# An attention and feed-forward layer: V in parts, the first normalisation on ScalarE, the last slots reordered

**Profiler page.** The page is one execution under the profiler, slowest core; times in us unless marked ns, Lnnn a source line. Parts: engine busy times, 40 slices in busy tenths (PEclk is TensorE's granted clock), DMA queues, the critical chain, the costliest instruction groups (busy, mean ns, idle before and its releaser), DMA issues.

```text
span 1084.3 us, 15004 instructions
## 1 busy us (share of the span) xinstructions
PE 1048.5 (97%) x5014; PEld 885.5 (82%) x5014; DVE 767.1 (71%) x2125; ACT 465.1 (43%) x1098; POOL 367.5 (34%) x256
## 2 busy tenths in 40 slices
PE   8799999999999999999999998799999999999997
PEld 7588888788888888888887887678888888888885
DVE  5576767788888888888888988775665355445656
ACT  6365455556555555565555453332222222222220
POOL 4246323333444334334434333551152033123101
PEclk9899999999999999999999999899999999999999
DMA  7677675756665665665473443511021011011022
GB/s 258 222 241 261 183 253 179 239 180 200 192 199 175 174 199 185 202 190 165 158 224 117 148 141 122 150 50 39 1 69 49 1 43 48 27 31 48 11 78 78
DMA packets 94846, 149.90 MB, mean 138 GB/s; under 512 B 8240, under 2 KB 59440, under 8 KB 94768
## 3 DMA queue, kind: packets, MB, share of 16 engines
q1 hardware_dynamic: 87856, 136.34, 40.2%
q10 hardware_dynamic: 6912, 12.59, 3.8%
HBM read 94.37 MB, written 54.53 MB: 137 GB/s over the span
## 4 chain that ended last, share of the span: by engine, by line
PE 85%; DVE 4%; ACT 3%; POOL 2%; DMA 2%; issue 2%; SPq 1%; POOLq 0%; ACTq 0%; DVEq 0%
PE ps L1205 64%; PE ps L1423 10%; PE ps L1241 10%; POOL wd_lo L551 1%; ACT probs L763 1%; SPq L397 1%; PE ps L1338 1%; DMA aside<-turned 1%; DMA raw<-in_w_q 1%; DVE resid_late L906 0%; DVE probs L1024 0%; DVE turned L1000 0%; DMA v_aside<-stage 0%; PE ps L1308 0%; DVE mid_lo L842 0%
## 5 line engine op out<-in xcount | busy, mean ns | idle before, releaser
L573 POOL TENSOR_TENSOR pt_lo<-pt_lo,pt_hi 128x512 fp32r<-128x512 f32 (+1 forms) x128 | 200.2, 1585 | 281.5 <-ACT pt_hi L714 280.6
L763 ACT ACTIVATE probs<-probs,negmax 128x128 f32<-128x128 f32 (+3 forms) x256 | 140.9, 552 | 204.6 <-DVE negmax L1029 204.6
L594 POOL TENSOR_SCALAR raw<-fraw,nthr 128x512 f32<-128x512 f32 x48 | 85.1, 1777 | 199.3 <-DVE wk_hi L923 78.4
L1205 PE MATMUL ps<-xt_hi,wa_lo 128*128 128x512 f32 x384 | 150.8, 393 | 0.0
L1205 PE MATMUL ps<-xt_lo,wa_hi 128*128 128x512 f32 x384 | 150.8, 393 | 0.0
L1205 PE MATMUL ps<-xt_hi,wa_hi 128*128 128x512 f32 x384 | 150.5, 392 | 0.0
L1000 DVE STREAM_TRANSPOSE turned<-probs 128x256 f32<-128x256 f32 (+1 forms) x384 | 137.5, 384 | 5.3 <-DMA aside<-turned 3.1
L1241 PE MATMUL ps<-pt_hi,vals 128*128 128x512 f32 (+3 forms) x512 | 123.8, 315 | 0.0
L1205 PE MATMUL ps<-wd_hi,mid_hi 128*128 128x512 f32 x256 | 102.3, 400 | 8.5 <-DVE resid_late L870 6.2
L1024 DVE CUSTOM_DVE_ANT_0 probs<-ps,mask 128x256 f32<-128x256 f32 (+2 forms) x192 | 102.3, 551 | 1.8 <-PE ps L1205 0.9
L746 ACT ACTIVATE probs<-ps,scales 128x512 f32<-128x512 f32 x64 | 44.2, 690 | 135.0 <-PE ps L1205 135.0
(11 more groups left out here) (136 smaller groups left out, 2164.6 us busy)
## 6 DMA issues: line engine op xcount, KB each, us to landing
aside<-turned SPq DMA_DIRECT2D x64, 640.0 KB, 3.0
pt_lo<-aside SPq DMA_DIRECT2D x256, 160.0 KB, 3.1
v_aside<-stage SPq DMA_DIRECT2D x16, 512.0 KB, 4.7
vals<-v_aside SPq DMA_DIRECT2D x16, 512.0 KB, 5.7
resid<-in_x_t SPq DMA_DIRECT2D x16, 256.0 KB, 4.9
raw<-in_w_q SPq DMA_DIRECT2D x16, 256.0 KB, 4.4
fraw<-in_w_up ACTq DMA_DIRECT2D x16, 256.0 KB, 3.1
raw<-in_w_dense SPq DMA_DIRECT2D x16, 256.0 KB, 5.2
```

The source lines that it names most:

```text
L573: nc.gpsimd.tensor_tensor(to, to.bitcast(F32), in_quarters(pt_hi[:, :], lo, hi).bitcast(F32), ALU.subtract).then_inc(pt_split, 1)
L594: nc.gpsimd.tensor_scalar(below[m % len(below)], fraw[:, m % FRAW, :], nthr[:, which:which + 1], None, ALU.is_lt).then_inc(below_done, 1)
L763: nc.scalar.activation(t, t, ACT.Exp, bias=negmax[:, n % 2, i:i + 1], scale=SCALE, accum_out=rowsum[:, n % 2, i:i + 1]).then_inc(exp_done, 1)
L1205: last = mm(bank_ap, w, v, start=n == 0, stop=n == len(terms) - 1)
```

**Timings so far.**

| what | value |
|---|---|
| time, median of three | 1084.51 us |
| the profiled execution: its own time, its span | 1086.06 us, 1084.3 us |
| busy PE / DVE / ACT / POOL | 97% / 71% / 43% / 34% |
| 0 to 40 us: PE busy, granted clock | 33.78 us, 1.00 |
| 40 to 190 us: PE busy, granted clock | 144.68 us of 150, 0.98 |
| 640 to 692 us | 48.62 us of 52, 0.97 |
| 692 to 745 us | 44.55 us of 53, 0.90 |
| 745 to 1060 us | 314.98 us of 315, 1.00 |
| one 128x512 matmul of the projections, mean | 0.393 us |

**Reference program.**

```python
# x: (4, 512, 512); 4 groups of 4 heads, 128 wide; D_EXPERT = 2048
q = einsum('bsh,he->bse', x, w_q).reshape(b, sq, GROUPS, HPG, KVC)
k, v = split(einsum('bsh,he->bse', x, w_kv), 2, axis=-1)      # 4 groups of 128 each
probs = softmax(where(causal, q @ k * KVC ** -0.5, -inf))
attn = einsum('bse,eh->bsh', ctx(probs, v), w_dense)
x = layernorm(x + attn)
wu, wg, wd = (ternary_quant(w) for w in (W_up, W_gate, W_down))  # clip(round(w / mean|w|), -1, 1) * mean|w|
hidden = silu(x @ wu.T) * (x @ wg.T)
return layernorm(x + hidden @ wd.T)
```

**Change tried.** The last x loads move behind the first turn. The stores of V's tiles are issued right behind a head's `aside` transfer, ahead of its turned loads, and V is fetched in four transfers of 128 KB, spread over slots. VectorE frees the late tile behind the mask and the maximum of a slot, not ahead of them. In groups 1 to 3 two of the four dense weights are split a slot earlier. The normalisation behind attention is done by ScalarE as an Identity with a scale and a bias, for which GpSimd makes two more small operations per batch. The transposes of batch 0's x1 become turns in slots 12 to 14, the compares and ternary weights are spread over slots 9 to 14, the first up and gate product stands in slot 15 ahead of the last two projection tiles, and the order behind slot 15 is another.

```diff
...
-        x1_slots = {12: 0, 13: 1, 14: 2, 15: 3}
-        stats_slots = {7: (0, (0, 1)), 9: (0, (2, 3)), 15: (1, (0, 1))}
-        aggregate_slots = {9: 0}
-        norm_slots = {10: (0, (0, 1)), 11: (0, (2, 3))}
-        tern_slots = {14: (0, 1), 15: (2, 3)}
+        stats_slots = {8: (0, 1), 9: (2, 3)}
+        aggregate_slot = 9
+        norm_slots = {10: (0, 1), 11: (2, 3)}
+        gap_tern = {10: 0, 11: 1}
+        end_tern = {13: 2, 14: 3}
+        below_slots = {9: 0, 10: 1, 12: 2, 13: 3}
...
+        for kt_, s, at in ((0, 12, behind), (1, 13, amid), (2, 13, behind), (3, 14, behind)):
+            at[(G - 1) * N + s].append(("x", 0, kt_))
...
-            return {5: (0, 1, 2, 3)} if g else {4: (0, 1), 5: (2, 3)}
+            return {5: (2, 3)} if g else {4: (0, 1), 5: (2, 3)}
+        def end_of(g):
+            return {4: (0, 1)} if g else {}
...
-            sp.wait_ge(x_split_pool, KT)
-            for piece in x_pieces[3 * KT:]:
-                load_first(piece)
...
-            def fetch_v(k):
+            def fetch_v(k, t):
                 g, b = divmod(k, B)
                 if g == 0:
-                    for t in range(QT):
-                        sp.wait_ge(v_sent[b][t], 16)
+                    sp.wait_ge(v_sent[b][t], 16)
                 if k >= 2:
                     sp.wait_ge(ctx_ready, START + (k - 1) * HPG)
-                sp.dma_start(vals[:, k % 2, :, :].rearrange("p l (t c) -> p (l t) c", t=QT).bitcast(F32),
-                             v_aside[b].rearrange("p l t c -> p (l t) c")[:, :, g * P:(g + 1) * P]).then_inc(
-                                 v_landed[k % 2], 16)
+                sp.dma_start(vals[:, k % 2, :, t * P:(t + 1) * P].bitcast(F32),
+                             v_aside[b][:, :, t, g * P:(g + 1) * P]).then_inc(v_landed[k % 2], 16)
...
-                for p in amid[head]:
+                for p in soon[head]:
                     keep_v(p)
...
-            tern_loads = {14: (3, 4), 15: (5, 6)}
+            tern_loads = {11: (3,), 12: (4,), 14: (5,), 15: (6,)}
...
-            fetches = {0: 1, 1: HPG, 2: 2 * HPG, 3: 3 * HPG + 1} | {k: k * HPG - 2 for k in range(B, G * B)}
-            fetch_at = {s: k for k, s in fetches.items()}
+            early_fetches = {1: ((0, 0), (0, 1), (0, 2), (0, 3)), 3 * HPG + 1: ((3, 3),)}
+            fetches = {4: ((1, 0), (1, 1)), 5: ((1, 2), (1, 3)), 7: ((2, 0), (2, 1)), 8: ((2, 2), (2, 3)),
+                       11: ((3, 0), (3, 1)), 12: ((3, 2),)}
+            fetches |= {k * HPG - 3 + t: ((k, t),) for k in range(B, G * B) for t in range(QT)}
...
-                    if head in (1, 3 * HPG + 1):
-                        fetch_v(fetch_at[head])
+                    for k, t in early_fetches.get(head, ()):
+                        fetch_v(k, t)
...
                     turn(head, head // 2, n % 2)
-                    for p in behind[head][:-1]:
-                        keep_v(p)
-                    if head in fetch_at and head not in (1, 3 * HPG + 1):
-                        fetch_v(fetch_at[head])
+                    if n == 0:
+                        if g < 1:
+                            sp.wait_ge(x_split_pool, KT)
+                            for piece in x_pieces[3 * KT:]:
+                                load_first(piece)
+                    for k, t in fetches.get(head, ()):
+                        fetch_v(k, t)
...
                 one_over_std(slice(0, QT), (batches + 1) * QT, batches)
+                if batches < B:
+                    nc.gpsimd.tensor_scalar(shift[:], mv[:, :, 0], -1.0, None, ALU.mult).then_inc(negated, 1)
+                    pool.wait_ge(negated, batches + 1)
+                    pool.wait_ge(rstd_done, batches + 1)
+                    nc.gpsimd.tensor_tensor(shift[:], shift[:], rstd[:], ALU.mult).then_inc(shift_done, 1)
...
+                    if g > G - 2:
+                        below_early(n)
...
+                    for m in end_of(g).get(n, ()):
+                        weight(current[m], "loop", g, g * PER_G + NW_FIRST + m + 1)
                     if g > G - 2:
-                        early_ffn(n)
+                        if n == aggregate_slot:
+                            batch_one_over_std(0)
+            batch_one_over_std(1)
             for m in (4, 5):
                 compare_below(m % 2, 0, m, m)
-            batch_one_over_std(1)
...
+            def end_high(g, n):
+                if n in end_of(g):
+                    act.wait_ge(turn_ready, turn_of["out", g * B - 1, QT - 1] + 1)
+                    for m in end_of(g)[n]:
+                        weight_high(current[m], g)
+            def turn_high(p):
                 kind, b, t = p
+                if kind == "x":
+                    act.wait_ge(turn_ready, turn_of[p] + 1)
+                    copy(xt_hi[:, t, b * S:(b + 1) * S], turn_bank(p)).then_inc(x1t_hi, 1)
...
+            def normalise(b, tiles=range(QT)):
+                act.wait_ge(shift_done, b + 1)
+                for t in tiles:
+                    r = resid_of(b)[:, t, :]
+                    nc.scalar.activation(r, r, ACT.Identity, bias=shift[:, t:t + 1],
+                                         scale=rstd[:, t:t + 1]).then_inc(ln_done, 1)
...
+                    if g > G - 2:
+                        if n in norm_slots:
+                            normalise(0, norm_slots[n])
...
             act.wait_ge(turn_done, G * N)
+            silu(0, 0)
+            normalise(1)
             ctx_evacuate(G * N - 2, B - 1, HPG - 2)
-            pt_high(G * N // 2 - 1, 1)
-            silu(0, 0)
             hidden_high(0, 0)
             silu(0, 1)
+            pt_high(G * N // 2 - 1, 1)
             hidden_high(0, 1)
             for m in (KT, KT + 1):
                 x1_high(m)
             silu(0, 2)
             ctx_evacuate(G * N - 1, B - 1, HPG - 1)
             hidden_high(0, 2)
+            normalise(2)
             silu(0, 3)
...
+                elif kind == "x":
+                    dve.wait_ge(x1t_hi, t + 1)
+                    at = slice(k * S, (k + 1) * S)
+                    done = low(xt_lo[:, t, at], turn_bank(p), xt_hi[:, t, at])
...
+            def gap_ffn(n):
+                if n == HPG:
+                    ffn_scales()
+                if n in stats_slots:
+                    dve.wait_ge(turn_freed, START + turn_of["out", (G - 1) * B, stats_slots[n][-1]] + 1)
+                    batch_stats(0, stats_slots[n])
+                if n == aggregate_slot:
+                    batch_aggregate(0)
+                if n in gap_tern:
+                    first_ternary(gap_tern[n])
...
+                if n in end_tern:
+                    first_ternary(end_tern[n])
...
-                    for p in late[head]:
-                        free_bank(p)
                     dve.wait_ge(scores_ready, head * 3 + 1)
                     first = probs[:, S_SBUF[0]:S_SBUF[0] + P]
...
+                    for p in late[head]:
+                        free_bank(p)
+                    if g > G - 2:
+                        gap_ffn(n)
                     reciprocal(head, par, 0)
...
-            free_bank(late[G * N][0])
-            batch_stats(1, (2, 3))
+            batch_stats(1)
             batch_aggregate(1)
-            ctx_low(G * N - 2, B - 1, HPG - 2)
             hidden(0, 0)
-            hidden_low(0, 0)
-            batch_normalise(1, 1)
             first_ternary(4)
             first_ternary(5)
+            free_bank(late[G * N][0])
+            ctx_low(G * N - 2, B - 1, HPG - 2)
+            hidden_low(0, 0)
             hidden(0, 1)
             hidden_low(0, 1)
+            first_ternary(6)
+            first_ternary(7)
             for m in (KT, KT + 1):
                 x1_low(m)
-            first_ternary(6)
-            first_ternary(7)
+            hidden(0, 2)
+            ctx_low(G * N - 1, B - 1, HPG - 1)
+            hidden_low(0, 2)
             dve.wait_ge(turn_freed, START + N_TURNS)
             batch_stats(2)
             batch_aggregate(2)
-            hidden(0, 2)
-            ctx_low(G * N - 1, B - 1, HPG - 1)
-            hidden_low(0, 2)
             for m in (KT + 2, KT + 3):
                 x1_low(m)
-            batch_normalise(2, 2)
             hidden(0, 3)
             hidden_low(0, 3)
             for t in range(QT):
...
+            def turn_x1(to, b, k):
+                for t in range(QT):
+                    last = nc.tensor.transpose(to[:, t * P:(t + 1) * P], resid_of(b)[:, t, k * P:(k + 1) * P], ident[:])
+                return last
...
+                if kind == "x":
+                    pe.wait_ge(ln_done, QT)
+                    done = turn_x1(turn_bank(p), k, t)
...
-                    if g > G - 2 and n in x1_slots:
-                        if x1_slots[n]:
-                            pe.wait_ge(x1t_split, x1_slots[n])
-                        else:
-                            pe.wait_ge(k_split, G * B)
-                        x1_transpose(x1_slots[n])
```

(80 more changed lines are left out.)

**Effect.** New time over old: 0.9961, so close to no change.

The changed kernel takes 1080.37 us (median of six runs, 1077.86 to 1083.16), the one before 1084.72 us beside it (six runs, 1083.9 to 1087.44). The ratio is 0.9961, 95% interval 0.9946 to 0.9975: faster by 0.4%, 4.4 us, where 16 us were forecast. The profiled execution took 1078.10 us with a span of 1076.3 us, so the traces differ by 8.0 us and the medians by 4.4; what made the other executions longer no trace shows.

What follows compares the result with a forecast made beforehand. The prediction took TensorE, busy 97% of the span, as the bound, so only its waits and the clock lost behind them could go. It summed 5 + 1 + 2 + 7 + 1 = 16 us to 1068.5 us, range 1062 to 1077.

Steps and rivals of the forecast that it cites:

- 1 us net: End of attention: the 2.35 us normalisation wait and slow products go, less new waits at third up and last context products.
- 7 for the last projection tile: End of attention: its 5.66 us wait for VectorE goes, plus another 2 us from ten slow first products; 7 us.
- 5 us of a 6.58 us wait: Slot 1 at the start: earlier stores of V's tiles save 5 us, the rest lost waiting for V before the first context product.
- 1 us of clock: At the start, 1 us of slow clock saved besides the slot 1 wait.
- V in parts, taken as 0: Fetching V in parts changes no wait of TensorE that shows elsewhere: 0 us.
- The weights' split, taken as 2 us: Start of three groups: projection tiles wait 2.4 us together for w_dense's split; two of four splits move earlier, saving 2 us.
- The way to the other side: Last six slots: ScalarE's added work and GpSimd's longer chain hold each some 3 us, ending at 1087 us; slower given 0.03.

**Why the prediction was wrong.**

**The main cause.** The change lost behind attention what it gained there. ScalarE's normalisation of batch 2 was put ahead of the fourth SiLU and the x1 casts in ScalarE's program order. So GpSimd's inverse deviation and shift (711.39 to 713.37 us) and four normalisations (2.94 us) came first; the SiLU began at 716.33 us, as they ended, and behind it hung a chain through VectorE's low parts and hidden product to the residual add that frees a PSUM bank. The third tile of the last dense projection waited 5.71 us, where the kernel before waited 0.52 us, and its 14 first products ran 0.43 us apart instead of 0.23, about 2.9 us more. With that one line moved behind the fourth hidden cast, the wait was gone and the kernel took 1073.84 us, ratio 0.9913 instead of 0.9961. In the changed kernel's trace this is the larger loss, 9.9 us against the forecast; the other, 5.3 us, is the lead of the start that was given back by slot 17.

**The step that failed: "1 us net" for the rest of the end of attention, on top of 7 for the last projection tile.** The prediction saw rightly that the waits of 5.66 and 2.35 us would go; both did. It also named new waits, at the third up product and the last context product: the first came with 1.90 us, the second did not, and 0.82 us came at the fourth up product. It did not follow ScalarE's new order as far as the dense projection. From slot 63 to the end of the kernel the change was forecast to win 8 us and lost 1.9.

**The start: right in its cause, undersized, and given back.** The forecast had 5 us of a 6.58 us wait and 1 us of clock. The lead (how much earlier than before a slot's first score product starts) was 9.0 us at slot 3. With the stores of V put back behind the turned loads it was 5.1 (that kernel took 1078.68 us, no more than the changed one), and with V fetched whole 5.5. So the order of the stores makes 3.9 us and the parts of V 3.5, each measured with the other in place; what the earlier masking and the moved x loads give was not measured.

What failed is the unspoken step that a lead at the start lasts. By slot 17 it was 0.72 us. A wait of 1.24 us ahead of slot 4, for which the profile shows no cause, and what followed it took 1.4 us; 2.6 us went in slot 6, as the last parts of V landed late; and 4.2 us went in slots 14 to 16. There the stores of the turned probabilities to DRAM, 640 KB each, were issued just behind 1 MB residual loads and took 7.3 and 9.8 us instead of 3.0, and VectorE, which may not overwrite what is being sent, stood still for up to 4.25 us. The three runs with these loads whole and V in parts lost 4.2 to 5.5 us there, the one with V whole 1.5. The kernel before had the same two loads, and its own stores took about 6.4 and 7.9 us, so the rows to see it were in its trace. Its second one, with the load ahead of it and the turned loads that wait for it:

```profile
196.16 0.43 SPq L479 DMA_DIRECT2D resid_late<-in_x  x1
198.04 0.34 SPq L438 DMA_DIRECT2D aside<-turned  x1
205.95 0.79 SPq L445 DMA_DIRECT2D pt_lo<-aside  x2
```

With these loads in parts of 256 KB spread over six slots, the lead rose by 2.0 us in slots 14 to 16 instead of falling, and the kernel took 1071.88 us, ratio 0.9900. Some 2.3 us of what its trace gained came behind slot 63, where the loads play no part. The Trainium skill, DMA: Bandwidth & Descriptors, section Queues, rings and completion order, says that a DMA engine consumes the descriptors of a queue's ring in order. By that rule a transfer issued just behind a large one on the same queue waits for it, and the trace agrees: 7.3 and 9.8 us behind 1 MB, 3.9 us behind one part of 256 KB and 5.2 us behind two.

**V in parts, taken as 0.** It was not: the parts gave 3.5 us of lead by slot 3, and then in slot 6 TensorE waited 2.28 us for a part that landed late. Fetched whole, V costs no wait in slot 6 but 2.37 us at the first context product; that kernel took 1074.85 us, ratio 0.9929, 3.5 us less than the changed kernel by the ratios. Its interval overlaps that of the change, so what the parts cost in all stays open.

**The weights' split, taken as 2 us.** The waits went. The lead grew by 0.85, 0.98 and 2.64 us at the three places, 4.5 in all; the third also had a wait on the low part of Q, 1.02 us, that went.

**Not foreseen.** In slots 59 to 63 the lead grew by another 4.6 us. In the kernel before, VectorE normalised two tiles of batch 0 ahead of the mask of slot 59, and the scores of slot 60 waited 1.77 us; those of slot 62 waited 1.38 us:

```profile
641.42 2.65 DVE L906 TENSOR_SCALAR resid<-resid,mv,rstd 128x512 f32<-128x512 f32 x2
...
652.63 0.36 PE L1338 MATMUL ps<-kt,qt_hi 128*128 128x256 f32 x1 [1.77 <-issue]
```

In the changed kernel ScalarE does this normalisation, and slot 60 has no such wait and slot 62 one of 0.17 us. That the one makes the other is read from the trace; no run took it apart. The prediction's list of waits ends at 640 us and its second timeline begins at 690, so it saw neither wait. The way to the other side that it named, ScalarE's added work holding the last six slots by some 3 us each, did not come.

Both repairs together, the moved normalisation and the residual loads in parts, took 1065.08 us (ratio 0.9816), 20 us below the kernel before. So these two places held 15.7 us, more than the 12 us that were missing. That the sum then passes the forecast of 16 us is in part luck: in the changed kernel's trace the start gave 3.0 us more than forecast by slot 3, the weights' split 2.5 and the slots 59 to 63 another 4.6.

**What to carry to other kernels.**

When an operation moves to an idle engine, follow what stands behind it in that engine's order to the next bank or buffer that TensorE needs; a share of 44% busy says nothing about it. A lead won early in a kernel lasts only if every later transfer keeps up: look for large, patient transfers issued just ahead of urgent ones, and split or move them. A place that shows a small cost in a trace can cost more when the work around it changes, as slot 16 did here (1.73 us of TensorE's wait before, 3.86 us after). Ask the trace for the waits of the whole span: a stretch that no row covers can hold several us.

**What the runs showed of the hardware.**

Behind the same wait of 5.7 us the slow products numbered 14 in the changed kernel, 14 in the one with V fetched whole, 9 in the one with the stores put back and 7 in the one with the residual loads in parts. So one wait cost up to about 1.4 us more in one execution than in another, an estimate from seven products at 0.20 us. While products ran 0.43 us apart instead of 0.23, the granted clock was 0.50 (722 to 727 us of the changed kernel), the lower of TensorE's two levels, 1.2 instead of 2.4 GHz.

ScalarE's Identity with a scale and a bias took 0.81 us for 128x512 and no table load: the trace has two of these (1.28 us each), one at the start and one ahead of the first SiLU, before and after. The Trainium skill, ScalarE: Activation LUTs, section Table sets: the hidden batching unit, says that cheap functions such as identity are in every set; the trace agrees.
